# Key loads moved past a block border, constants kept on chip, and maxima copies shared by ScalarE and VectorE

## The edit

The 18 loads of the keys are issued at the start of the second block, not at the end of the first. The identity (f32), the identity in bf16 and the mask are kept in tiles that both blocks share; the last two are loaded with the context during the last group of the first block, and the second block loads none of them. In the loop, TensorE turns the maxima behind step 2, not step 3. ScalarE copies heads 0 and 1, one behind each of exponentials 4 and 5; it copied two behind each. VectorE copies heads 2 and 3 behind its reductions of step 5, once ScalarE's two are done.

```diff
+        self.ident = ctx.enter_context(nc.sbuf_tensor("ident", [P, P], F32))
+        self.ident_b = ctx.enter_context(nc.sbuf_tensor("ident_b", [P, P], BF16))
+        self.head_mask = ctx.enter_context(nc.sbuf_tensor("head_mask", [P, REP], F32))
...
-            for name, dst in (("wk", early.wk), ("ctxT", early.ctxT), ("wv", early.wv), ("wq", early.wq)):
+            for name, dst in (("wk", early.wk), ("ctxT", early.ctxT), ("wv", early.wv), ("wq", early.wq),
+                              ("ident_b", early.ident_b[:]), ("head_mask", early.head_mask[:])):
                 sp.dma_start(dst, A[name]).then_inc(early.loaded, 16)
...
             sp.dma_start(early.k_parts_d.rearrange("j p t -> p j t"), early.k_parts[:]).then_inc(early.k_out, 16)
-            sp.wait_ge(early.ones_set, RING)
-            sp.wait_ge(early.k_out, 16)
-            for kv in range(RING):
-                load_keys(sp, early, kv)
             sp.wait_ge(vec_step, V["ln"])
...
         @block.sync
         def _(sp):
-            sp.dma_start(ident[:], A["ident"]).then_inc(const_in, 16)
-            sp.dma_start(ident_b[:], A["ident_b"]).then_inc(const_in, 16)
-            sp.dma_start(head_mask[:], A["head_mask"]).then_inc(const_in, 16)
+            sp.wait_ge(early.ones_set, RING)
+            sp.wait_ge(early.k_out, 16)
+            for kv in range(RING):
+                load_keys(sp, early, kv)
...
-            act.wait_ge(const_in, 3 * 16)
-            for h in range(REP):
+            act.wait_ge(early.loaded, 6 * 16)
+            for h in range(2):
                 max_row(0, 0, h)
 
             def head(kv, s, more=True):
                 for n in range(2, 8):
                     exps(kv, n)
                     if n in (4, 5) and more:
-                        for h in (2 * n - 8, 2 * n - 7):
-                            max_row(kv + 1, (s + 1) % RING, h)
+                        max_row(kv + 1, (s + 1) % RING, n - 4)
...
+            def max_row(kv, s, h):
+                dve.wait_ge(m_row_done, REP * kv + 2)
+                rows = slice(ROWS, ROWS + MROWS)
+                nc.vector.tensor_scalar(q_st[s][rows, h, :], odd_ps[rows, :], head_mask[rows, h:h + 1], None, ALU.mult
+                                        ).then_inc(m_row_done, 1)
...
                         row_max(kv + 2, (s + 2) % RING, n - 8 + AHEAD)
+                    if rest and n == 5:
+                        max_row(kv + 1, (s + 1) % RING, 2)
+                        max_row(kv + 1, (s + 1) % RING, 3)
                 normalise(kv)
 
             for n in range(8):
                 row_max(0, 0, n)
-            for n in range(AHEAD):
+            row_max(1, 1, 0)
+            dve.wait_ge(early.loaded, 6 * 16)
+            for h in (2, 3):
+                max_row(0, 0, h)
+            for n in range(1, AHEAD):
                 row_max(1, 1, n)
...
-            pe.wait_ge(const_in, 3 * 16)
             turn(x_acc, xT_ready, 4)
...
-                    if rest and n == 3:
+                    if rest and n == 2:
                         max_rows(kv + 1, s1)
```

More of the change, by code:

```diff
@@ L126, in ssm_block @@
         out_ps = [bank("out_ps%d" % t) for t in range(TT)]
-        ident = sb("ident", [P, P])
+        ident = early.ident
         causal = sb("causal", [P, P])
@@ L1041, in keys @@
             def keys(b):
-                pe.wait_ge(early.loaded, 4 * 16)
+                pe.wait_ge(early.loaded, 6 * 16)
                 if b == 0:
@@ L1093, in attention_ffn_block @@
                  sc_ps[1][:, 0, :], sc_ps[1][:, 1, :], pv_ps[:], odd_ps[:]]
-        ident = sb("ident2", [P, P])
+        ident, ident_b, head_mask = early.ident, early.ident_b, early.head_mask
         ctxT, wq = early.ctxT, early.wq
         v_tok, k_st, st_in = early.v_tok, early.k_st, early.st_in
-        head_mask = sb("head_mask", [P, REP])
         wo = sb("wo", [P, KD, D])
@@ L1110, in attention_ffn_block @@
         first = sb("first", [P, P])
-        ident_b = sb("ident_b2", [P, P], BF16)
         x1T = sb("x1T", [P, KD, T])
@@ L1147, in attention_ffn_block @@
         sel_b = sb("sel_b", [P, NB, 2, NE])
-        const_in = sem("const_in")
         wo_in = sem("wo_in"); w1_in = sem("w1_in"); w2_in = sem("w2_in"); small_in = sem("small_in")
```

## The computation

```python
q = (query @ Wq).reshape(b, sq, NUM_HEADS, HEAD_DIM).transpose(0, 2, 1, 3)      # 32 heads of 16
k = (key @ Wk).reshape(b, sk, NUM_KV_HEADS, HEAD_DIM).transpose(0, 2, 1, 3)     # 8 key heads
v = (value @ Wv).reshape(b, sk, NUM_KV_HEADS, HEAD_DIM).transpose(0, 2, 1, 3)
k = jnp.repeat(k, rep, axis=1); v = jnp.repeat(v, rep, axis=1)                  # rep = 4
scores = jnp.einsum('bhqd,bhkd->bhqk', q, k) * scale
probs = jax.nn.softmax(scores, axis=-1)
out = jnp.einsum('bhqk,bhkd->bhqd', probs, v)
return out.transpose(0, 2, 1, 3).reshape(b, sq, DIM) @ Wo
```

## The kernel as it stood

| what | us |
|---|---|
| time, median of 3 runs (lowest, highest) | 1101.94 (1101.93, 1104.76) |
| the profiled execution's own time | 1105.65 |
| its span | 1103.9 |
| TensorE busy over the span | 1002.2 (91%) |
| VectorE busy | 818.6 (74%) |
| ScalarE busy | 625.8 (57%) |
| GpSimd busy | 413.0 (37%) |

### One profiled run, no edit

How to read it: one execution, slowest core, us unless ns; L and a number is a source line. 1 busy time by engine, 2 the same in 40 slices (tenths; PEclk the granted TensorE clock), 3 DMA queues, 4 the chain that set the end, 5 groups by cost and what they waited for, 6 DMA issues and landing times. The chain is left out here.

```text
span 1103.9 us, 18791 instructions
## 1 busy us (share of the span) xinstructions
PE 1002.2 (91%) x5746; PEld 709.4 (64%) x5746; DVE 818.6 (74%) x1332; ACT 625.8 (57%) x1074; POOL 413.0 (37%) x326
## 2 busy tenths in 40 slices
PE   5589999999999999999999999999767889869995
PEld 4467877877878787787877878787531223235442
DVE  6798888978989998897998999886527677233413
ACT  4587667577585766757758576672212776800200
POOL 1046546536645554653654555466300011000000
PEclk9899999999999999999999999999975999997998
DMA  5635534533544543443454454521027311000000
GB/s 176 210 129 163 163 116 132 178 115 134 162 139 123 165 157 111 140 170 122 136 162 133 123 171 153 205 90 39 33 61 285 110 36 43 1 0 1 1 0 38
DMA packets 46031, 127.68 MB, mean 116 GB/s; under 512 B 7472, under 2 KB 13232, under 8 KB 45232
## 3 DMA queue, kind: packets, MB, share of 16 engines
q1 hardware_dynamic: 46000, 127.29, 34.9%
HBM read 123.47 MB, written 3.80 MB: 115 GB/s over the span
## 5 line engine op out<-in xcount | busy, mean ns | idle before, releaser
L884 PE MATMUL proj_ps<-h_hi,w_hi 128*128 128x512 f32 x568 | 229.8, 405 | 0.7 <-DVE w_lo L644 0.7
L884 PE MATMUL proj_ps<-h_hi,w_lo 128*128 128x512 f32 x568 | 222.3, 391 | 0.0
L654 DVE SCALAR_TENSOR_TENSOR conv_acc<-proj_ps,conv_w,conv_acc 128x510 f32<-128x510 f32 (+2 forms) x237 | 176.8, 746 | 61.3 <-ACT conv_acc L429 37.7
L884 PE MATMUL proj_ps<-h_lo,w_hi 128*128 128x512 f32 x568 | 222.0, 391 | 0.0
L354 POOL TENSOR_TENSOR y_tmp<-y_tmp,gate 128x512 f32<-128x512 f32 x64 | 130.2, 2035 | 226.2 <-DVE y_tmp L693 226.2
L429 ACT ACTIVATE conv_acc<-proj_ps,conv_b,conv_w 128x512 f32<-128x512 f32 x79 | 61.4, 777 | 162.4 <-PE proj_ps L884 161.9
L644 DVE TENSOR_TENSOR w_lo<-w_raw,w_hi 128x512 fp32r<-128x512 f32 x144 | 136.6, 970 | 13.0 <-ACT w_hi L421 13.0
L884 PEld LDWEIGHTS proj_ps<-h_hi,w_lo 128*128 128x128 f32 x568 | 106.9, 188 | 24.0
L884 PEld LDWEIGHTS proj_ps<-h_hi,w_hi 128*128 128x128 f32 x568 | 107.1, 188 | 22.9 <-DVE h_lo L639 1.5
L884 PEld LDWEIGHTS proj_ps<-h_lo,w_hi 128*128 128x128 f32 x568 | 107.2, 189 | 20.1
L1326 DVE TENSOR_REDUCE nmax<-max_ps 128x1 f32<-128x512 f32 x128 | 82.5, 686 | 32.1 <-PE max_ps L1474 30.7
(11 more groups left out here) (245 smaller groups left out, 1613.5 us busy)
## 6 DMA issues: line engine op xcount, KB each, us to landing
w_raw<-in_w_main SPq DMA_DIRECT2D x72, 512.0 KB, 3.3
m_mat<-acs_rows SPq DMA_DIRECT2D x64, 512.0 KB, 5.2
wo_raw<-in_w_out SPq DMA_DIRECT2D x32, 512.0 KB, 3.3
off_mat<-exp_acs SPq DMA_DIRECT2D x64, 256.0 KB, 4.3
w<-in_w SPq DMA_DIRECT2D x2, 3072.0 KB, 16.4
q_st<-q_parts_d SPq DMA_DIRECT2D x48, 64.0 KB, 2.3
early_space<-in_ctxT SPq DMA_DIRECT2D x1, 2048.0 KB, 8.5
k_st<-k_parts_d SPq DMA_DIRECT2D x48, 32.0 KB, 1.8
```

The costliest lines, as they stand in the source:

```text
L654: ins = nc.vector.scalar_tensor_tensor(acc[:, :, k:], src[:, :, :SEQ - k], conv_w[:, col, KC - 1 - k], acc[:, :, k:], ALU.mult, ALU.add)
L884: ins = nc.tensor.matmul(ps[:], w[:, n % WR, k, :], h[:, k, :], start=k == 0 and i == 0, stop=k == KD - 1 and i == 2)
```

## Timing with the edit

Change in run time: -0.81%.

The changed kernel takes 1095.11 us (median of 7 runs, 1089.11 to 1096.10) against 1101.95 us (median of 7, 1099.05 to 1106.88): a ratio of 0.9919, 95% interval 0.9892 to 0.9946. It is faster, by 6.8 us where 17.8 were forecast, and outside the range.

The account below looks back on a forecast made before the run. Two stretches were taken to matter: the sync queue at the block border and TensorE's waits in the key-head loop. 14.2 + 5.6 - 2 = 17.8 us saved gave 1084.1; predicted 1084 us, 8 in 10 between 1079.5 and 1089.

Parts of the forecast that it names:

- The border: Between the two blocks: with key loads moved and constants kept, TensorE's transposes start near 795.1, 14.2 us earlier.
- The query path: Second block before the first scores: sharing the sync queue with key loads costs at most 1 us, cancelled by faster transposes.
- The start of the attention: Before the first head: VectorE waits for ScalarE's two copies, then makes its own, delaying the first exponentials about 2 us.
- The loop: Key-head loop: both TensorE waits for exponentials go, VectorE's reductions come 1.1 late; 0.8 us net per head, seven heads, 5.6 us.
- The cost of VectorE's two copies: Key-head loop: estimated at 0.65 us each from VectorE's reductions, 1.29 for two reads of the same length.
- The rival that VectorE, with two more copies a head, has too much to do: Experiment moving VectorE's copies one step earlier: key heads would stay above 16 us, time 1093 to 1096; no chance given.
- The rival that the moved key loads disturb the loop: Experiment with the border half alone: key heads would stay near 16.5 us, time near 1095, copies harmless; no chance given.

## Looking back

### Why the prediction was wrong

The main cause of the outcome: the border between the two blocks gave what was forecast, and the loop over the key heads, which was to give 5.6 us, took 5.8. In the loop the two copies of the maxima that VectorE took over stood in the wrong place. The scores of the next key head, asked for in step 6 of the 8 steps of a head, wait for all four copies, and VectorE began its two only behind its reductions of step 5. So TensorE stood 2.14 us in six of the seven heads that prepare a next one, and then ran for a while at half its clock. With the two copies moved one step forward, and nothing else, the changed kernel fell from 1095.11 to 1080.97 us, and its loop from 124.22 to 110.39 us.

- The border. The forecast was that the transposes start 14.2 us earlier, since the key loads no longer hold the end of the first block and no constants are loaded behind it. They start 14.19 us earlier, counted from the store of the keys (15.09 to 0.90 us). With this half of the change alone (key loads and constants moved, all copies as before) the kernel took 1087.85 us against 1100.87, 13.0 us less. Right. How much of it is the key loads' and how much the constants' was not tried.
- The query path. At most 1 us was charged for a sync queue that the queries now share with the key loads, and faster transposes were to cancel it. With the key loads and constants moved and the copies as before, the stretch from the transposes to the first value products fell from 42.62 to 41.32 us; the first 8 transposes went from 1.97 us at a granted clock of 0.50 to 1.06 at 1.00. Right, with 1.3 us to spare.
- The start of the attention. About 2 us were forecast for VectorE's waiting for ScalarE's two copies and then making its own. The stretch from the transposes to the first value products is 43.77 us in the changed kernel and 41.32 without the change to the copies: 2.45 us. Right, though it was not tried by itself.
- The loop, the step that failed. The prediction said that both waits for the exponentials would go, that VectorE's copies would make only its next reductions late, by 1.1 us, and that a head would gain 0.8 us. The waits did go (one of 0.58 us is left at the loop's end). But the reader that decides is not the next reduction: it is the first scores of the next head, in step 6, which wait on the count of all four copies. That was to be read from the code (the scores of step 0 wait for four copies, and step 6 of a head issues them for the next), and the trace gave the time at which the reductions of step 5 end. A head took 16.77 us, not 15.04 less 0.8. The idea itself held where the place was right: with VectorE's copies one step earlier TensorE's wait was 0.58 us, a head took 14.33 us and the loop 8.1 us less than before.
- The price of that wait had a second part that the prediction did not have. Ahead of it TensorE's granted clock is 1.00; in the 5 us in which it starts again it is 0.66, and 8 value products take 1.08 us, not 0.64. With 8 products put into the wait the clock stayed at 1.00, the wait ended within 0.1 us of where it had ended, and a head took 15.31 us on average, not 16.75: some 1.4 us a head is the clock's, over half of the 2.5 us by which a head missed the forecast. Without it the one long wait used up about what the two short ones had cost. The Trainium skill, "TensorE: Matmul & The Clock Gate", section "Why this matters for your kernels", warns of idle gaps between bursts of products above a length that it names, behind which the clock drops. The trace differs in the length: the gap of 2.14 us is shorter than the one named there, and the clock dropped behind it all six times. The two waits before, 0.99 and 0.71 us, left it at 1.00 over 33 us of the loop, but behind one pair, at 925.78 us, it dropped too, and that head took 16.24 us.
- The cost of VectorE's two copies was estimated at 1.3 us from two reductions (1.29), and the pair took 1.43. This term was too small by 0.13 us a head and decides nothing. One copy by itself took 0.755 us. The Trainium skill, "VectorE: DVE Perf Modes", section "The TRN2 errata", gives a formula for reads from PSUM by which 512 elements would take some 0.66 us, an estimate from that page; the trace does not agree, and the 0.755 us stand.
- The sum. The loop came out at +5.8 us where -5.6 was forecast, 11.4 us apart; 1084.1 plus 11.4 is 1095.5, and 1095.11 was measured, within the scatter of the seven runs. The other terms held: -14.19 for the border where -14.2 was forecast, and +1.15 from the transposes to the first value products where +2 was.
- The rival that VectorE, with two more copies a head, has too much to do is refuted: with the same work one step earlier, heads took 14.33 us and the kernel 1080.97.
- The rival that the moved key loads disturb the loop is refuted too: with the key loads moved and the copies as before a head took 15.03 us.

### What to carry to other kernels

When work moves from one engine to another, list everything that waits for its result, and set the earliest of these readers against the time at which the new engine can begin. Here the engine's order decided and not its load: one step in VectorE's order was worth 14 us, as much as the whole border. The wait that left TensorE idle had to be priced together with the slower products that the trace shows behind it, and many short waits of 12.8 us in all did not cost the same as six long ones of equal sum.

### What the runs showed of the hardware

A gap of 2.14 us in TensorE's work, in six heads, was followed each time by a fall of the granted clock, as to a mean of 0.66 over the 5 us from 866 us. Pairs of gaps of 0.99 and 0.71 us in the loop of the kernel before mostly left it at 1.00, and once did not (8 products of 1.08 us at 925.78 us). 8 products put into the gap of 2.14 us kept the clock at 1.00. The copy of 12 partitions by 512 elements from PSUM took VectorE 0.755 us and ScalarE 0.68 us in the changed kernel, so VectorE was the slower engine for it:

```profile
L1262 ACT ACTIVATE q_st<-odd_ps,head_mask x16: 664/680/682, 824.5 to 945.0; 12x512 bf16<-12x512 f32 x16
L1329 DVE TENSOR_SCALAR q_st<-odd_ps,head_mask x16: 749/755/761, 825.9 to 946.4; 12x512 bf16<-12x512 f32 x16
```

These are the durations of one copy in the changed kernel (least, median and most, in ns).
